# Two heads' value matmuls with stacked high and low columns, and the cross part summed on VectorE

**Trace summary.** How to read it: one execution, slowest core, us unless ns; L and a number is a source line. 1 busy time by engine, 2 the same in 40 slices (tenths; PEclk the granted TensorE clock), 3 DMA queues, 4 the chain that set the end, 5 groups by cost and what they waited for, 6 DMA issues and landing times.

```text
span 1379.7 us, 32853 instructions
## 1 busy us (share of the span) xinstructions
PE 1345.1 (97%) x11598; PEld 1297.7 (94%) x11598; DVE 966.3 (70%) x2677; ACT 815.4 (59%) x2212; POOL 530.7 (38%) x913
## 2 busy tenths in 40 slices
PE   4999999999999999999999998999999999999999
PEld 3899999999998999999999998999999999999998
DVE  5777777777787777777777775544437777777754
ACT  3666766666666666667666664543226666566532
POOL 3644544544457434434434467776140000000040
PEclk9999999999999999999999999999999999999999
DMA  5060000000000004000000100110045656656621
GB/s 175 2 250 17 10 9 17 17 2 17 25 2 24 25 1 177 25 1 25 24 2 24 33 2 32 47 32 9 1 168 168 206 191 208 214 192 206 199 69 62
DMA packets 65185, 100.30 MB, mean 73 GB/s; under 512 B 4736, under 2 KB 53504, under 8 KB 65024
## 3 DMA queue, kind: packets, MB, share of 16 engines
q1 hardware_dynamic: 63488, 94.00, 20.7%
q0 software_dynamic: 1536, 4.20, 0.9%
HBM read 81.93 MB, written 16.25 MB: 71 GB/s over the span
## 4 chain that ended last, share of the span: by engine, by line
PE 89%; POOL 5%; DVE 2%; issue 2%; ACT 2%; DVEq 0%; ACTq 0%; POOLq 0%
PE ps_pj L47 10%; PE ps_pj L48 10%; PE ps_pj L49 10%; PE ps_t L797 9%; PE ps_s L787 7%; PE ps_pv L47 6%; PE ps_pv L49 6%; PE ps_pv L48 6%; PE ps_s L47 4%; PE ps_aux L47 4%; PE ps_aux L48 4%; PE ps_aux L49 4%; PE ps_s L48 4%; PE ps_s L49 4%; PE ps_t L830 1%
## 5 line engine op out<-in xcount | busy, mean ns | idle before, releaser
L555 POOL TENSOR_SCALAR probs<-probs,inv 128x256 f32<-128x256 f32 x512 | 240.6, 483 | 388.9 <-DVE inv L1227 388.6
L1028 ACT ACTIVATE probs<-scores,nb 128x256 f32<-128x256 f32 x512 | 255.1, 500 | 227.7 <-DVE nb L1217 214.8
L1217 DVE CUSTOM_DVE_ANT_0 scores<-ps_s,maskf 128x256 f32<-128x256 f32 x512 | 186.9, 420 | 64.7 <-PE ps_s L787 63.6
L1231 DVE TENSOR_TENSOR probs_t_lo<-ps_t,probs_t_hi 128x512 fp32r<-128x512 f32 x256 | 175.5, 686 | 14.1 <-ACT probs_t_hi L1035 2.6
L1089 ACT ACTIVATE gelu<-ps_pj 128x512 f32<-128x512 f32 x92 | 55.0, 598 | 188.6 <-PE ps_pj L49 188.6
L797 PE MATMUL ps_t<-ident,probs 128*128 128x128 f32 x1024 | 142.6, 282 | 12.0 <-POOL probs L555 12.0
L1277 DVE TENSOR_TENSOR ps_s<-ps_s,gelu 128x512 f32<-128x512 f32 x92 | 64.4, 700 | 126.2 <-PE ps_s L49 126.1
L1035 ACT ACTIVATE probs_t_hi<-ps_t 128x512 fp32r<-128x512 f32 x256 | 148.5, 580 | 3.3 <-PE ps_t L797 3.3
L47 PE MATMUL ps_pv<-probs_t_hi,vpad_lo 128*128 128x256 f32 x512 | 145.4, 284 | 0.0
L48 PE MATMUL ps_pv<-probs_t_lo,vpad_hi 128*128 128x256 f32 x512 | 145.2, 284 | 0.0
L49 PE MATMUL ps_pv<-probs_t_hi,vpad_hi 128*128 128x256 f32 x512 | 145.1, 283 | 0.0
(11 more groups left out here) (228 smaller groups left out, 4691.6 us busy)
## 6 DMA issues: line engine op xcount, KB each, us to landing
raw<-in_L_ffn_W SPq DMA_DIRECT2D x45, 1024.0 KB, 5.0
slot_rows<-hin SPq DMA_DIRECT2D x5, 768.0 KB, 8.0
xin<-slot_rows SPq DMA_DIRECT2D x15, 256.0 KB, 6.3
slot_out<-hin SPq DMA_DIRECT2D x15, 256.0 KB, 6.1
rows<-in_x SPq DMA_DIRECT2D x8, 256.0 KB, 2.8
after_self<-rows SPq DMA_DIRECT2D x8, 256.0 KB, 2.1
rows<-after_self SPq DMA_DIRECT2D x8, 256.0 KB, 2.7
cin<-in_ctx SPq DMA_DIRECT2D x8, 256.0 KB, 3.0
```

Source lines behind the costliest of these rows:

```text
L555: last = pool.tensor_scalar(PR[:, h, t, :], PR[:, h, t, :], inv[:, h, t:t + 1], 1.0, ALU.mult, ALU.mult)
L1028: last = act.activation(PR[:, h, t, :], SM[:, h, t, :], ACT.Exp, bias=nb[:, h, t:t + 1], scale=-1.0, accum_out=sums[:, h, t:t + 1])
L1217: last = dve.tensor_tensor_reduce(SM[:, h, t, :], ps_s[h][:, t * S:(t + 1) * S], maskf[:, i // PAIRS % 2, :], -SCALE, -LOWEST, ALU.add, AL ...
L1231: dve.tensor_tensor(flat(PT[1][:, i % 2, h, :, :]), ps_t[h][:, :], flat(PT[0][:, i % 2, h, :, :]).bitcast(F32), ALU.subtract).then_inc(t_l ...
```

**Starting point.**

| what | value |
|---|---|
| median time of 3 runs | 1382.0 us (1380.91 to 1383.21) |
| profiled execution, its time | 1381.49 us |
| span of the profile | 1379.7 us |
| TensorE busy | 1345.1 us, 97% |
| VectorE busy | 966.3 us, 70% |
| ScalarE busy | 815.4 us, 59% |
| GpSimd busy | 530.7 us, 38% |
| value matmuls, three forms of 512 | 145.4, 145.2 and 145.1 us busy, 284 ns each |
| ScalarE high part of a 128 x 512 bank of probabilities | 580 ns |
| VectorE low part of the same bank | 686 ns |
| chain that ended last | TensorE 89% of the span |

**Reference program.**

```python
def attention(x, ctx, mask, wq, wk, wv, wo, bo):
    ...
    sim = jnp.where(mask[:, None, None, :], neg, sim)
    attn = jax.nn.softmax(sim, axis=-1)
    out = jnp.einsum('bhij,bhjd->bhid', attn, v)
    out = out.transpose(0, 2, 1, 3).reshape(b, n, INNER)
    return out @ wo + bo
```

**Patch.** The high and low value columns of one head stand side by side in one stationary operand of 128 columns (`v_stack`). Two matmuls for each half of the keys (by the low and the high probabilities) replace three. The output of a head then has the product with the high values in partitions 0 to 63 and the one with the low values in 64 to 127, and each head has its own 256 columns of the bank. ScalarE copies the lower 64 partitions out (`cross`), VectorE adds them to the upper ones a step later (`joined`), and then ScalarE takes the high part and GpSimd, no longer VectorE, the low part of the heads. The zero padding and its memsets go. VectorE and ScalarE handle the extra bank at the end of the step that makes it, no longer in the next step. TensorE's order of work is as before.

```diff
--- before.py
+++ after.py
@@ -218,7 +218,8 @@
              for n, k in enumerate(KINDS)}
         stage = at("stage", 64 * KB, [P, 4 * WCOLS])
         PT = at("probs_t_hi", 104 * KB, [P, 2, 2, ST, S], F32R), at("probs_t_lo", 112 * KB, [P, 2, 2, ST, S], F32R)
-        VP = at("vpad_hi", 120 * KB, [P, 2, ST, HG, P], F32R), at("vpad_lo", 128 * KB, [P, 2, ST, HG, P], F32R)
+        VS = at("v_stack", 120 * KB, [P, 2, ST, HG, 2, DH], F32R)
+        cross, joined = at("cross", 128 * KB, [DH, 2, S]), at("joined", 130 * KB, [P, 2, S])
         QK = at("qk_hi", 136 * KB, [P, 2, 2, S], F32R), at("qk_lo", 144 * KB, [P, 2, 2, S], F32R)
         OT = at("heads_t_hi", 140 * KB, [P, 4, S], F32R), at("heads_t_lo", 148 * KB, [P, 4, S], F32R)
         SM = at("scores", 152 * KB, [P, 2, ST, S])
...
@@ -568,6 +569,12 @@
             def both(ap):
                 return ap.unsqueeze(1).to_broadcast([P, ST, D])
 
+            def lo_of_pair(i):
+                pool.wait_ge(o_hi, i + 1)
+                wait(pool, out_done, i - 3)
+                pool.tensor_tensor(OT[1][:, i % 4, :], joined[:, i % 2, :], OT[0][:, i % 4, :].bitcast(F32),
+                                   ALU.subtract).then_inc(o_lo, 1)
+
             def norm_input(u):
                 pool.wait_ge(xstat_ready, u + 1)
                 norm_rows(0, rows[u % RING], rows[u % RING]).then_inc(qrow_ready, 1)
...
@@ -691,6 +698,8 @@
                 if i + 1 < NPAIR:
                     normalise(i + 1, 0)
                     normalise(i + 1, 1)
+                if i >= 2:
+                    lo_of_pair(i - 2)
                 split_late(i)
                 if p == 0:
                     residual(u)
...
@@ -702,6 +711,8 @@
                     norm_output(u - 1)
                 if p == 5 and u >= 1:
                     affine_output(u - 1)
+            lo_of_pair(NPAIR - 2)
+            lo_of_pair(NPAIR - 1)
             for i in range(NPAIR, NPAIR + 4):
                 split_late(i)
             bias_rows(0)
...
@@ -801,12 +812,14 @@
             def attend(i):
                 g, p = i // 2, i % PAIRS
                 pe.wait_ge(pj_lo, EVENT[("v", g)] + 1)
-                wait(pe, o_lo, i)
+                wait(pe, joined_ready, i)
                 for h in range(2):
                     pe.wait_ge(t_lo, 2 * i + h + 1)
                     for j in range(ST):
-                        last = product(pe, ps_pv[:, 0:S], tuple(v[:, g % 2, j, 2 * (i % 2) + h, :] for v in VP),
-                                       tuple(x[:, i % 2, h, j, :] for x in PT), h == 0 and j == 0, h == 1 and j == ST - 1)
+                        v = VS[:, g % 2, j, 2 * (i % 2) + h, :, :].rearrange("p s d -> p (s d)")
+                        for x in (PT[1], PT[0]):
+                            last = pe.matmul(ps_pv[:, h * S:(h + 1) * S], v, x[:, i % 2, h, j, :], start=h == 0 and j == 0 and x is PT[1],
+                                             stop=j == ST - 1 and x is PT[0], skip_group_check=True)
                 last.then_inc(pv_done, 1)
 
             def output(i):
...
@@ -986,12 +999,12 @@
                 else:
                     down(step, range(FC))
 
-        def vpad_half(vp, g, odd):
-
-            return vp[:, g % 2, :, odd:HG:2, DH * odd:DH * odd + DH]
-
-        def v_half(bank, odd):
-            return bank[:, :].rearrange("p (t h d) -> p t h d", t=ST, d=DH)[:, :, odd:HG:2, :]
+        def v_part(g, s):
+
+            return VS[:, g % 2, :, :, s, :].rearrange("p t h d -> p (t h) d")
+
+        def v_rows(bank):
+            return bank[:, :].rearrange("p (a d) -> p a d", d=DH)
 
         def flat(ap):
             return ap.rearrange("p a b -> p (a b)")
...
@@ -1009,11 +1022,8 @@
                 bank = ps_pj[m % 2]
                 act.wait_ge(pj_done, m + 1)
                 if kind == "v":
-                    if k == 0:
-                        act.wait_ge(pad_ready, 2)
                     wait(act, pv_done, 2 * (k - 1))
-                    for odd in range(2):
-                        last = act.activation(vpad_half(VP[0], k, odd), v_half(bank, odd), ACT.Copy)
+                    last = act.activation(v_part(k, 0), v_rows(bank), ACT.Copy)
                 elif kind == "qk":
                     wait(act, s_done, 2 * (k - 1))
                     last = act.activation(flat(QK[0][:, k % 2, :, :]), bank[:, :], ACT.Copy)
...
@@ -1034,10 +1044,14 @@
                 wait(act, pv_done, i - 1)
                 act.activation(flat(PT[0][:, i % 2, h, :, :]), ps_t[h][:, :], ACT.Copy).then_inc(t_hi, 1)
 
+            def cross_of_pair(i):
+                act.wait_ge(pv_done, i + 1)
+                act.activation(flat(cross[:, :, :]), ps_pv[DH:P, :], ACT.Copy).then_inc(cross_ready, 1)
+
             def hi_of_pair(i):
-                act.wait_ge(pv_done, i + 1)
+                act.wait_ge(joined_ready, i + 1)
                 wait(act, out_done, i - 3)
-                act.activation(OT[0][:, i % 4, :], ps_pv[:, 0:S], ACT.Copy).then_inc(o_hi, 1)
+                act.activation(OT[0][:, i % 4, :], joined[:, i % 2, :], ACT.Copy).then_inc(o_hi, 1)
 
             early(0)
             early(1)
...
@@ -1049,20 +1063,22 @@
             early(4)
             exps(0, 0)
             exps(0, 1)
+            hi_of_bank(extra_event(-1))
             for i in range(NPAIR):
-                extra = extra_event(i - 1)
-                if extra is not None:
-                    hi_of_bank(extra)
+                extra = extra_event(i)
+                hi_of_probs(i, 0)
                 if i + 1 < NPAIR:
                     exps(i + 1, 0)
-                hi_of_probs(i, 0)
-                if i + 1 < NPAIR:
                     exps(i + 1, 1)
                 if i + 2 < NPAIR:
                     hi_of_bank(("qk", i + 2))
                 hi_of_probs(i, 1)
+                if extra is not None:
+                    hi_of_bank(extra)
+                if i >= 2:
+                    hi_of_pair(i - 2)
                 if i >= 1:
-                    hi_of_pair(i - 1)
+                    cross_of_pair(i - 1)
                 if i == 2 * PAIRS:
                     act.wait_ge(wg_in, 16)
                     act.activation(WG[0][:, :], flat(wg_raw[:, :, :]), ACT.Copy).then_inc(wg_split, 1)
...
@@ -1231,10 +1247,14 @@
                 dve.tensor_tensor(flat(PT[1][:, i % 2, h, :, :]), ps_t[h][:, :], flat(PT[0][:, i % 2, h, :, :]).bitcast(F32),
                                   ALU.subtract).then_inc(t_lo, 1)
 
-            def lo_of_pair(i):
-                dve.wait_ge(o_hi, i + 1)
-                dve.tensor_tensor(OT[1][:, i % 4, :], ps_pv[:, 0:S], OT[0][:, i % 4, :].bitcast(F32),
-                                  ALU.subtract).then_inc(o_lo, 1)
+            def join_pair(i):
+
+                dve.wait_ge(cross_ready, i + 1)
+                wait(dve, o_lo, i - 1)
+                for h in range(2):
+                    last = dve.tensor_tensor(joined[h * DH:(h + 1) * DH, i % 2, :], ps_pv[0:DH, h * S:(h + 1) * S], cross[:, h, :], ALU.add)
+                last.then_inc(joined_ready, 1)
+
 
             def residual_sum(u):
                 dve.wait_ge(out_done, PAIRS * (u + 1))
...
@@ -1362,8 +1382,6 @@
                 join()
 
             dve.memset(hin[:, :, :, :], 0.0).then_inc(zero_ready, 1)
-            for vp in VP:
-                dve.memset(vp[:, :, :, :, :].rearrange("p a b c d -> p (a b c d)").bitcast(F32), 0.0).then_inc(pad_ready, 1)
             input_stats(0)
             early(0)
             early(1)
...
@@ -1377,15 +1395,15 @@
             early(4)
             invert_sums(0, 0)
             invert_sums(0, 1)
+            lo_of_bank(extra_event(-1))
             late_hi_pieces(-1)
             for i in range(NPAIR):
                 u, p = i // PAIRS, i % PAIRS
                 if i + 1 < NPAIR:
                     masked_max(i + 1, 0)
                     masked_max(i + 1, 1)
-                extra = extra_event(i - 1)
-                if extra is not None:
-                    lo_of_bank(extra)
+                if i >= 2:
+                    join_pair(i - 2)
                 if i + 1 < NPAIR:
                     invert_sums(i + 1, 0)
                 lo_of_probs(i, 0)
...
@@ -1394,8 +1412,9 @@
                 if i + 2 < NPAIR:
                     lo_of_bank(("qk", i + 2))
                 lo_of_probs(i, 1)
-                if i >= 1:
-                    lo_of_pair(i - 1)
+                extra = extra_event(i)
+                if extra is not None:
+                    lo_of_bank(extra)
                 late_hi_pieces(i)
                 if i == 2 * PAIRS:
                     dve.wait_ge(wg_split, 1)
...
@@ -1406,8 +1425,9 @@
                     output_stats(u - 1)
                 if p == 1 and u + 1 < B:
                     input_stats(u + 1)
-            lo_of_pair(NPAIR - 1)
+            join_pair(NPAIR - 2)
             late_hi_pieces(NPAIR + 1)
+            join_pair(NPAIR - 1)
             lo_of_hidden(0)
             residual_sum(NTURN - 1)
```

(12 more changed lines are left out.)

**Outcome.** Change in run time: +2.4%.

The changed kernel takes 1416.59 us (median of 8 executions, 1413.84 to 1418.5) against 1382.44 us before (8 executions beside it): a ratio of 1.0244, 95% interval 1.0232 to 1.0255. It is slower, by 34 us. The profiled execution took 1416.55 us, its span is 1414.8 us. The granted TensorE clock, as a mean over the span, was 0.993 of full speed (0.996 before), too small a difference for 2.4% of the time.

A forecast was written before the change was run, and what follows sets the result against it. TensorE was taken to set the pace at 6.36 us a pair in attention; 0.48 us saved less 0.4 us waited a pair gave some 10 us, plus 1 or 2 us from memsets: 1370 us, range 1336 to 1400.

The forecast's parts named there:

- The saving, 0.48 us a pair: TensorE's value matmuls in attention: 12 to 8 a pair at 0.12 us, 61 us over 128 pairs if nothing new waits.
- The join gates TensorE, since it stands behind the maxima: Value matmuls wait for VectorE's join behind four maxima: 0.2 to 0.3 us in plain steps, about 0.45 us behind value projections.
- Row work "not in full", 0.4 us a pair in all: VectorE's statistics ahead of the maxima, 0.3 us a pair, partly hidden; all waits together lose 0.4 of the 0.48 us saved.
- The strongest way to the other side: VectorE's statistics, residual sum and bank splits delay the join fully: 0.65 us a pair against 0.48, about 1404 us; slower 0.29.
- The memsets that go, 1 or 2 us: At the kernel's start, the memsets that go were to gain 1 or 2 us.

**Why the prediction was wrong.**

The main cause: TensorE's value matmuls wait for VectorE's join of the pair before, and the changed order puts the join behind the four maxima, the maxima behind the low part of the last bank of the step before, and, between bank and maxima, the row work. TensorE's weight loads stood idle for 93.0 us there, while the eight instead of twelve matmuls per pair gave back 61 us: 93 - 61 = 32 us, near the 34 us measured. With the value matmuls moved to the end of TensorE's step, and nothing else changed, the idle time was 1.7 us and the kernel took 1327.8 us, 89 us less than the changed kernel and 3.9% less than the kernel before. The added work of the three other engines is therefore not what costs; what costs is how late the join comes for TensorE.

The account from the runs: 1382.4 - 61.4 (four matmuls at 0.12 us, 128 times) = 1321.0 us would be the time without a new wait. The kernel with the value matmuls last is 7 us above it; where they go stays open. The join behind the maxima adds about 50 us: with the bank back in the next step, where in nearly every step this wait alone is left, the kernel took 1371.4 us. The bank and the row work ahead of the maxima add the other 45 us (1416.6 - 1371.4), of which 29 us are the place of the row statistics and the residual sum: with these done ahead of the bank the kernel took 1388.0 us. The idle time of the weight loads before the value matmuls follows: 93.0 us at 1416.6, 65.5 us at 1388.0, 46.9 us at 1371.4 and 1.7 us at 1327.8 us.

- **The saving, 0.48 us a pair: right.** The undisturbed step without a wait is 5.75 us against 6.23 us. The Trainium skill, TensorE: Matmul & The Clock Gate, Back-to-back issue gap, has 262 cycles at 2.4 GHz for 256 columns, for matmuls without their weight loads; that makes an estimate of 0.11 us. The trace has a little more, 0.12 us from start to start with a weight load for each matmul, at a granted clock of 1.00 (500 to 600 us).
- **The join gates TensorE, since it stands behind the maxima: right in kind, small in size for a plain step.** A wait of 0.2 to 0.3 us was forecast for a plain step and 0.45 us behind a value projection. In a plain step the value matmuls started 3.60 us after the scores instead of 3.27 us, and TensorE then needed 0.19 us to its second matmul instead of 0.12 us, 0.40 us in all; behind a value projection they started at 3.66 us, 0.46 us in all, as forecast. Two terms of the sum were off: the two sums of the join took 0.84 us and not 0.7 us, and TensorE comes to the value matmuls at 3.27 us and not at 3.19 us (the kernel before showed this, since the first two projection matmuls start 0.20 us apart). Of the 0.48 us saved only 0.08 us (6.23 to 6.15 us) was left in a plain step and 0.02 us behind a value projection.
- **Row work "not in full", 0.4 us a pair in all: the step that failed.** The prediction's waits came to 0.65 us a pair: 0.35 us for the join (0.25 us in half of the steps, 0.45 us in the others) and 0.3 us for statistics, at 1.2 us in two steps of eight. It then lowered the sum to 0.4 us, since the bank's split (its low part, on VectorE) would partly hide in the scores. Beside the 0.35 us for the join this left 0.05 us a pair for the row work. It took off about 32 of the 47 us by which the forecast of 1370 us was short. The split did not hide the row work: VectorE could not begin it until 0.74 us after the scores started, for it waited for TensorE's last projection matmul and ScalarE's 0.60 us copy, and was free again at 1.35 us, when it could have begun the maxima at 1.27 us. Everything behind the split then delayed the maxima in full: they started at 2.40 us, and such steps took 7.28 and 7.73 us instead of 6.24 and 6.67 us. The sum also left out the context bank with the residual sum in the cross attention (6.82 instead of 6.24 us), and the weight pieces that VectorE casts in the turns of exchange (one turn 53.0 to 58.0 us).

  In all 93.0 / 128 = 0.73 us a pair was waited, not 0.4. With the row work ahead of the bank an ordinary turn of eight self-attention steps took 49.98 us, where 50.31 us before less 8 x 0.48 us would be 46.47: the join alone costs 0.44 us a pair, more than the 0.4 us forecast for everything. The changed kernel took 52.07 us for that turn (52.13 us against 50.47 in the cross attention), so the row work costs 0.26 and 0.21 us a pair.
- **The strongest way to the other side, each delay in full, 0.65 us a pair and 1404 us: this is what happened,** in its mechanism, and still 13 us short of the measured time. It had been given as the rival and not as the likely case, though the order of VectorE's work in the diff already said that statistics stand between a bank that ends with TensorE's step and maxima that begin the next. The sum of an ordinary turn, about 0.67 us a pair, is near its 0.65 us, by a join that cost more (0.44 instead of 0.35 us) and row work that cost less (0.21 to 0.26 instead of 0.3 us); most of the rest was lost in the first turn (54.9 to 61.2 us) and in the two turns in which new weights are brought in. That the weight pieces cost by their place too is shown by the kernel with the bank back in the next step: its turn with the same pieces took 52.2 us, not 58.0.
- **The memsets that go, 1 or 2 us: about right.** The first scores start at 16.2 us instead of 18.5 us; no run put the memsets back alone.
- **A cure near the place can move the wait.** With the join between the maxima of the two heads the wait before the value matmuls nearly went, but ScalarE's exponentials of the second head, the reciprocal and the low part of queries and keys came later, and TensorE waited for those: the step was 6.01 us and not 5.75 us, the kernel took 1379.5 us.

The Trainium skill, Perfetto Trace Analysis, Identifying the Most-Contended Engine, judges TensorE by its useful arithmetic and the busy share of its weight loads, not by the busy share of its matmuls. The trace agrees: from 500 to 600 us the matmuls were busy for 93.12 us in the changed kernel (100.00 us before), the weight loads for 86.17 us (95.67 us before). The idle time of the weight loads less the saving is 93.0 - 61 = 32 us, near the measured loss; that of the matmuls (71.4 - 61 = 10 us) is not.

**What to carry to other kernels.**

When work goes from the engine that sets the pace to one with room, ask in which place of that engine's order its result is made, and how soon the pacing engine asks for it: here 1.4 us of distance on TensorE was worth 89 us, and no engine did less work than in the changed kernel. Work that must wait for the end of another engine's step (here the split of the last bank) holds up all that stands behind it in that engine's order, so put independent work ahead of it (28.6 us here). Moving the gating work itself earlier also helped (37 us), but something else then came late in its place. Count each piece between the late input and the gate in full, in every kind of step, unless the trace shows the gap that it hides in.

**What the runs showed of the hardware.**

In 125 of 128 steps of the changed kernel the first two value matmuls start some 0.19 us apart, and the rest 0.12 us apart; in the kernel before, where they never wait, it is 0.12 us for all but 2 steps. So each wait costs some 0.07 us more than the late start of the first matmul, about 9 us over all steps. A wait is not the only thing that goes with this: the first two projection matmuls, which follow the transposes, are 0.20 us apart in the kernel before, without any wait.

VectorE's sum over 64 partitions of 256 columns took 414 ns, as long as its split of the heads before the change, over 128 partitions of 256 columns (414 ns): half the partitions saved nothing, and two sums of half height cost twice one of full height.

GpSimd's low part of 128 x 256, read from the joined tile, took 736 ns where VectorE's, read from PSUM, took 414 ns. On GpSimd it delayed almost nothing: in the kernel with the value matmuls last TensorE's output projection waited for it 0.4 us in 350 us.
